# Four convolutions over eight images on one core: the diagonal layer rearranged, TensorE's loop over images written out

## The chip, the core and the metric

One core of a Trainium2 chip runs the whole program. It has a matrix engine (TensorE), a vector engine (VectorE), a scalar engine (ScalarE), GpSimd (POOL) and SyncE (SP); the last two issue most of the DMAs. The metric is the time of one execution on the device in microseconds. Before the change it was 3256.6 us, the median of three runs (3250.5 to 3259.43).

## The reference

The input x has shape (8, 16, 512, 512): eight images, sixteen channels, fp32. Four layers follow each other, each adding a convolution of the group-normalised input (8 groups of 2 channels, statistics over the whole image):

```
x = x + conv0(gn(x))   # 3x3, reflect padding; the weights are a softmax-weighted mix of 3 experts,
                       # weighted by the image's channel means: needs the statistics of raw x
x = x + conv1(gn(x))   # 3x3, circular (written with FFTs)
x = x + conv2(gn(x))   # 3x3, circular
x = x + conv3(gn(x))   # 5 taps on the diagonal: kernel = filter_w[..., None] * eye(5), zero padding 2
```

The images are independent. Within an image each layer needs the mean and variance of the whole result before it.

## The kernel before, in words

An image stays in SBUF through all four layers, in the tile `image` with 25 slots. A slot holds one unit: four rows of each of eight strips, 128 partitions by `K` = 4 blocks of 518 columns. There are 16 units an image. Each unit is computed in two half units (`n` = 0 to 31), and each half is evicted from PSUM by ScalarE in one piece of 128x1024. Normalisation is folded into the weights (`weights`, L746) and into one offset per channel, so that a layer's first matmul waits for the last statistics of the layer before.

**Square layers (layers 0 to 2).** `square_half` (L851 on) issues 24 matmuls (32 in layer 2) per half, each seen as two instructions in the trace. Half of them read the unit itself and half read a shifted copy, which two DMAs of SP (lower) and two of POOL (upper) make in a ring of three buffers, three units ahead (`next_rows`). The copies of `capture` serve the last unit. ScalarE evicts (`evict_half`), VectorE takes statistics (`half_statistics`), POOL writes the padding columns (`wrap_unit`).

**Diagonal layer (layer 3).** `diagonal_half` issues 16 matmuls per half, in the order of units `ORDER` = 0, 15, 14, ... 1 (a `turn` is one unit); three PSUM buffers (`TURNS`) let TensorE be three halves ahead of ScalarE. ScalarE writes the result to one of three stage buffers (`out_half`), SP stores it, 1 MB a turn, and ScalarE waits on `x_out` before it uses the buffer again. POOL first writes the columns beyond the border in all 16 units (`level_unit`). The first output column needs a separate small product: `edge_columns`, 160 instructions of one to 15 columns, after half `EDGE_AFTER` = 7. It reads column values from all units, so the loads of the next image wait for it (`edge_conv`), except that of the first unit of `ARRIVAL`.

**The next image.** Its raw units are loaded by POOL, one queue: five (`EARLY`) during layer 2 to spare slots, eleven (`ARRIVAL`) during the diagonal layer, each to the slot whose unit the diagonal layer has finished. VectorE takes raw statistics of each. After the diagonal layer comes the `head`: mean, variance, POOL's inverse root, routing logits, ScalarE's Exp, the mix of the experts and the weights of layer 0, with small TensorE products between (`raw_group_mean` L1014, `variance` L1021, `routing_logits` L1028, `flat_square` L982).

**Order of the work.** Each engine runs its own program, a loop over images (`Fori`) in the order in which the code stands; a semaphore wait holds everything behind it on that engine. Because the image number is a register there, each wait is three instructions: `to_reg`, a wait on `filled`, and the wait.

Of the kernel before, what the change touches and what calls it, by code (L numbers as in the profile page):

```python
# [12 lines left out]
RAW_SLOTS = (20, 21, 22, 23, 24, *range(6, UNITS), 19)  # L13
FIRST_SLOTS = (5, 4, 3, *(16, 17, 18) * 4)
# [31 lines left out]
EDGE_AFTER = 7  # L46
# [9 lines left out]
def build(nc, x, experts, w12, w3, eye_square, eye_diagonal, averages, small, inside, out, edges):  # L56
# [4 lines left out]
    with ctx:  # L61
# [23 lines left out]
        raw_stats = sb("raw_stats", [P, UNITS, K, 6])  # L85
        raw_mean = sb("raw_mean", [P, 1])
# [32 lines left out]
        edge_out = sem("edge_out")  # L119
        edge_conv = sem("edge_conv")  # L120
# [73 lines left out]
        def out_uses(b):  # L194
            return len(range(b, UNITS, STAGES))
# [32 lines left out]
        def stage_rows(turn):  # L228
            return slot_run(STAGE_SLOTS[turn % STAGES])[:, 0:K * W]
# [11 lines left out]
        def _(sp):  # L241
            def next_rows(img, layer, u):
# [9 lines left out]
                if layer == 0 and RING <= u < RING + STAGES:  # L252
                    with sp.If(img > 0):
                        level = sp.to_reg(img * (out_uses(u % STAGES) * DMA))
                        sp.wait_ge(filled, 1)
                        sp.wait_ge(x_out[u % STAGES], level)
# [8 lines left out]
            def first_rows(following, u):  # L265

                level = sp.to_reg(following * (LAYERS * HALVES) - HALVES + (2 * ORDER.index(FIRST_SLOTS[u] - 1) + 2))
# [21 lines left out]
            def store(img, turn):  # L289
# [5 lines left out]
                             stage_rows(turn)).then_inc(x_out[turn % STAGES], DMA)  # L295
# [40 lines left out]
        def _(pool):  # L336
# [41 lines left out]

            def load_after(img, u, layer, n):
# [13 lines left out]
            def next_rows(img, layer, u):  # L393
# [9 lines left out]
                if layer == 0 and RING <= u < RING + STAGES:  # L403
                    with pool.If(img > 0):
                        level = pool.to_reg(img * (out_uses(u % STAGES) * DMA))
                        pool.wait_ge(filled, 1)
                        pool.wait_ge(x_out[u % STAGES], level)
# [8 lines left out]
            def first_rows(following, u):  # L416

                level = pool.to_reg(following * (LAYERS * HALVES) - HALVES + (2 * ORDER.index(FIRST_SLOTS[u] - 1) + 2))
# [27 lines left out]
            pool.wait_ge(filled, 1)  # L446
            for u in (*EARLY, *ARRIVAL):
# [741 lines left out]
```

## Time and profile before

| | |
|---|---|
| median of three runs | 3256.6 us |
| profiled execution, its own time | 3256.17 us |
| its span | 3254.1 us |
| mean granted TensorE clock | 0.943 |
| TensorE matmuls busy | 2823.7 us (87%), 51470 instructions |
| weight loads busy | 1249.6 us (38%) |
| VectorE / ScalarE / POOL busy | 1487.4 (46%) / 1161.9 (36%) / 683.9 us (21%) |
| DMA moved | 687.57 MB, 211 GB/s in the mean |
| HBM | 136.95 MB read, 134.49 MB written |

Busy time of an engine is the sum of its instructions. A busy TensorE is not TensorE at its peak, since the ends of matmuls are modelled. In a timeline the bracket gives the idle time of the engine before a piece and what released it; "issue" means that the profile shows nothing that it waited for. A granted clock of 1 is 2.4 GHz, of 0.5 is 1.2 GHz.

### The profile page before, as it was taken

What the parts mean: (1) busy time and instruction counts of PE and PEld (TensorE: products, weight loads), DVE (VectorE), ACT (ScalarE), POOL (GpSimd) and SP (SyncE); (2) the same over time, 40 slices, a digit from 0 to 9 for tenths busy, and PEclk for the clock granted to TensorE, in tenths of its full rate; (3) what the DMA queues carried; (4) which work ended last, traced back from release to release, by engine and by line L of the source; (5) the groups of instructions that cost most, each with busy time, mean ns of one, the idle gap of its engine ahead of it and who ended that gap; (6) DMA issues with size and microseconds to landing.
All of it is one profiled execution on the core that took longest, in us unless ns stands there. A gap on an engine that the chain in (4) does not pass through costs nothing.

```text
span 3254.1 us, 124192 instructions
## 1 busy us (share of the span) xinstructions
PE 2823.7 (87%) x51470; PEld 1249.6 (38%) x51470; DVE 1487.4 (46%) x2696; ACT 1161.9 (36%) x1147; POOL 683.9 (21%) x2122
## 2 busy tenths in 40 slices
PE   1999869998699986999869998799987999879997
PEld 0354423343235542334324553233532335324443
DVE  5544345544455444554344544454534545345441
ACT  0432334423334333333333333333333333433334
POOL 2221212212122121221212222122121221212211
PEclk9999889999899998999889998899998999989999
DMA  7767488764877658777587675876758767687645
GB/s 262 211 189 194 150 322 208 194 189 164 314 193 206 201 181 300 186 191 211 191 285 184 184 227 196 276 184 180 222 226 261 185 177 207 265 247 185 168 125 209
DMA packets 115312, 687.57 MB, mean 211 GB/s; under 512 B 30976, under 2 KB 31616, under 8 KB 34048
## 3 DMA queue, kind: packets, MB, share of 16 engines
q0 software_dynamic: 56320, 339.54, 34.8%
q1 hardware_dynamic: 58368, 339.40, 34.0%
q8 instruction: 430, 7.05, 0.9%
q14 instruction: 194, 1.59, 0.1%
HBM read 136.95 MB, written 134.49 MB: 83 GB/s over the span
## 4 chain that ended last, share of the span: by engine, by line
PE 82%; DMA 7%; issue 6%; DVE 3%; ACT 1%; POOL 1%; DVEq 0%; SPq 0%; another core or an unknown queue 0%; ACTq 0%; POOLq 0%
PE psum L879 69%; PE psum L908 11%; DMA out<-image 5%; DMA image<-x 2%; ACT image L543 1%; DVE stats L652 1%; ACT image L519 1%; PE psum L925 0%; POOL root L372 0%; PE psum L1007 0%; PE psum L982 0%; DMA image<-image 0%; DVE square_w L746 0%; POOL image L448 0%; DVE agg L682 0%
## 5 line engine op out<-in xcount | busy, mean ns | idle before, releaser
L879 PE MATMUL psum<-image,square_w 64*32 64x512 f32 x40960 | 2270.3, 601 | 95.9 <-issue 55.8
L879 PEld LDWEIGHTS psum<-image,square_w 64*32 64x32 f32 x40960 | 1019.7, 108 | 1305.5 <-issue 1255.5
L527 ACT ACTIVATE image<-psum,square_offset 128x1024 f32<-128x1024 f32 x720 | 803.8, 1116 | 1513.1 <-PE psum L879 1328.0
L639 DVE BATCH_NORM_STATS2 stats<-image 128x6 f32<-128x512 f32 x720 | 499.4, 694 | 1073.6 <-ACT image L527 1067.4
L908 PE MATMUL psum<-image,diagonal_w 64*32 64x512 f32 x8192 | 502.2, 633 | 103.7 <-issue 75.0
L411 POOL DMA_DIRECT2D image<-image x360 | 177.7, 494 | 1590.9 <-PE psum L879 858.9
L640 DVE BATCH_NORM_STATS2 stats<-image 128x6 f32<-128x512 f32 x720 | 487.0, 676 | 0.0
L622 DVE BATCH_NORM_STATS2 raw_stats<-image 128x6 f32<-128x512 f32 x512 | 315.4, 680 | 340.0 <-DMA image<-x 326.4
L543 ACT ACTIVATE image<-psum,offset 128x1024 f32<-128x1024 f32 x232 | 251.3, 1113 | 372.0 <-DMA out<-image 154.6
L908 PEld LDWEIGHTS psum<-image,diagonal_w 64*32 64x32 f32 x8192 | 171.6, 111 | 406.6 <-issue 406.0
L413 POOL DMA_DIRECT2D image<-image x360 | 176.4, 490 | 20.4 <-issue 18.2
L377 POOL DMA_DIRECT2D image<-x x112 | 61.3, 547 | 310.1 <-PE psum L908 173.4
L350 POOL COPY image<-image 128x4 f32<-128x4 f32 (+1 forms) x256 | 52.2, 204 | 243.6 <-ACT image L527 195.1
L372 POOL TENSOR_TENSOR root<-var_eps,minus_half 128x1 f32<-128x1 f32 x32 | 17.9, 559 | 337.5 <-DVE var_eps L730 242.8
L1014 PE MATMUL psum<-agg,group_avg_sb 128*128 128x1 f32 x18 | 3.7, 273 | 70.2 <-DVE agg L710 70.2
L519 ACT ACTIVATE image<-psum,square_offset 128x512 f32<-128x512 f32 x48 | 33.0, 688 | 54.9 <-PE psum L879 54.9
L757 DVE SCALAR_TENSOR_TENSOR square_offset<-psum,mean 128x1 f32<-128x1 f32 x16 | 2.5, 159 | 106.7 <-PE psum L982 106.7
L351 POOL COPY image<-image 128x4 f32<-128x4 f32 x256 | 50.1, 196 | 0.0
L982 PE MATMUL psum<-raw_mean,square_w 64*32 64x1 f32 x216 | 4.5, 191 | 48.2 <-DVE square_w L746 48.2
L1003 PE MATMUL psum<-early_agg,group_avg_sb 128*128 128x2 f32 x48 | 8.5, 247 | 41.6 <-issue 41.6
L524 ACT ACTIVATE image<-psum,square_offset 128x512 f32<-128x512 f32 x48 | 33.0, 688 | 25.8 <-DVE stats L648 23.1
L648 DVE BATCH_NORM_STATS2 stats<-psum 128x6 f32<-128x512 f32 x48 | 33.5, 699 | 18.7 <-PE psum L879 18.3
(88 smaller groups left out, 576.1 us busy)
## 6 DMA issues: line engine op xcount, KB each, us to landing
image<-image SPq DMA_DIRECT2D x752, 259.0 KB, 5.2
image<-image POOLq DMA_DIRECT2D x744, 259.0 KB, 5.2
image<-x POOLq DMA_DIRECT2D x128, 1036.0 KB, 11.0
out<-image SPq DMA_DIRECT2D x128, 1024.0 KB, 12.2
image<-image SPq DMA_DIRECT2D x16, 194.2 KB, 5.4
image<-image POOLq DMA_DIRECT2D x16, 194.2 KB, 4.2
image<-image POOLq DMA_DIRECT2D x32, 64.8 KB, 4.6
image<-image SPq DMA_DIRECT2D x16, 64.8 KB, 6.3
```

Source lines behind the costliest of these rows:

```text
L350: nc.gpsimd.tensor_copy(edge(u, -wide, wide), edge(u, W - wide, wide))
L377: pool.dma_start(slot_run(native(0, u)), dram_unit(x, following, u)).then_inc(raw_in[u], DMA)
L411: pool.dma_start(rows_of(shifted(layer, u), SIDE, Q), rows_of(native(layer, u), SIDE + Q, Q)).then_inc(upper_in[ring_of(u)], DMA)
L413: pool.dma_start(rows_of(shifted(layer, u), SIDE + Q, Q), rows_of(native(layer, u + 1), SIDE, Q)).then_inc(upper_in[ring_of(u)], DMA)
L519: nc.scalar.activation(image[:, u, 2 * m, at:at + W], psum[:, n % 4, 0, :], ACT.Identity, bias=square_offset[:, :], scale=1.0).then_inc(fi ...
L527: nc.scalar.activation(image[:, u, 2 * m:2 * m + 2, at:at + W], psum[:, n % 4, :, :], ACT.Identity, bias=square_offset[:, :], scale=1.0).t ...
L543: nc.scalar.activation(stage_half(turn, 2 * m, 2), psum[:, n % TURNS, :, :].rearrange("p h w -> p (h w)"), ACT.Identity, bias=offset[:, 0: ...
L622: last = nc.vector.bn_stats(raw_stats[:, u, k, :], image[:, slot, k, PAD:PAD + W])
L639: nc.vector.bn_stats(stats[:, u, 2 * m, :], image[:, u, 2 * m, at:at + W])
L640: nc.vector.bn_stats(stats[:, u, 2 * m + 1, :], image[:, u, 2 * m + 1, at:at + W]).then_inc(stats_done, 1)
L879: last = nc.tensor.matmul(psum[Q * cg:Q * cg + Q, n % 4, h, :], *p[t], start=(t == 0), stop=(t == taps(layer) - 1), tile_position=(SIDE * ...
L908: last = nc.tensor.matmul(psum[Q * k:Q * k + Q, n % TURNS, h, :], diagonal_weights(from_h, block), image[SIDE * from_h:SIDE * from_h + SID ...
```

## The change

TensorE's loop over images becomes a Python loop, so that its instructions stand eight times in the program and all its waits are on constants, one instruction each. The other four engines keep their loops. In the diagonal layer:

- VectorE copies the six border columns of all units to `edge_taps` (the memory of `stats`) as soon as POOL has written them, and signals `edge_kept`. The edge product reads this copy; it moves from after half 7 to after half 21. The loads of the next image wait for `edge_kept`.
- Two units (`LATE`: 5 and 6) are not loaded in the diagonal layer but by POOL at the start of layer 0 of their own image, behind the copies of ring unit 3, once the last two stores have left slots 6 and 7.
- Units 5, 6 and 7 (`PEEKED`) are loaded once more, earlier, into spare slots in layers 1 and 2, only for their statistics. Unit 7's statistics thus don't wait for its load proper, which stays in the diagonal layer.
- The stage buffers are five: slots 16, 17 and 15 in rotation, and 6 and 7 for the last two turns. Slot 15 becomes free because raw unit 14 now goes to slot 18. ScalarE waits for `edge_kept` before it writes to slot 15 (half 6).
- The head's small products stand inside the layer: mean after half 26, variance after 27, logits after 29, weights and flat product after 31. Exp stands after ScalarE's half 30. `flat_diagonal` moves ahead of half 0. POOL's inverse root stands before the copies of ring unit 2.
- In the prologue the ring copies come after fourteen of the sixteen loads.

```diff
-RAW_SLOTS = (20, 21, 22, 23, 24, *range(6, UNITS), 19)
-FIRST_SLOTS = (5, 4, 3, *(16, 17, 18) * 4)
+RAW_SLOTS = (20, 21, 22, 23, 24, *range(6, UNITS - 1), 18, 19)
+FIRST_SLOTS = (5, 4, 3, *(16, 17, 15) * 4)
...
-STAGE_SLOTS = (16, 17, 18)
+STAGE_SLOTS = (16, 17, 15, 6, 7)
 STAGES = len(STAGE_SLOTS)
-EARLY = (0, 1, 2, 3, 4)
-EARLY_AT = (1, 3, 5, 7, 9)
-ARRIVAL = (15, 14, 13, 12, 11, 10, 9, 8, 7, 6, 5)
+TURN_STAGE = (0, 1, 0, 2, 1, 0, 2, 1, 0, 2, 1, 0, 2, 1, 3, 4)
+LATE = (5, 6)
+PEEKED = (5, 6, 7)
+PEEK_SLOTS = (20, 21, 23)
+PEEK_AT = ((1, 2), (1, 7), (2, 0))
+EARLY = (4, 2, 0, 1, 3)
+EARLY_AT = (1, 3, 5, 8, 10)
+ARRIVAL = (15, 14, 13, 12, 11, 10, 9, 8, 7)
+MEAN_AFTER, VARIANCE_AFTER, LOGITS_AFTER, FLAT_AFTER = 26, 27, 29, 31
...
-EDGE_AFTER = 7
+EDGE_AFTER = 21
+EDGE_TAPS = 6
...
+        edge_taps = stats
...
         def padded_level(img, layer, units):
-            return img * UNITS + (UNITS if layer == 0 and units > len(EARLY) else units)
+            if layer > 0:
+                return img * UNITS + units
+            return img * UNITS + (len(EARLY) if units <= len(EARLY) else UNITS - 1 if units == LATE[1] else UNITS)
...
+            sp.wait_ge(padded[0], UNITS - 2)
             for u in range(RING):
                 next_rows(0, 0, u)
...
+            def peek_next(img, j):
+
+                following = nc.s_assert_within(img + 1, 1, N_IMG - 1, skip_runtime_bounds_check_because="only images before the last come here")
+                level = pool.to_reg(conv_level(img, 0, HALVES - 1))
+                pool.wait_ge(filled, 1)
+                pool.wait_ge(conv_done, level)
+                pool.dma_start(slot_run(PEEK_SLOTS[j]), dram_unit(x, following, PEEKED[j])).then_inc(peeked[j], DMA)
...
+            def load_late(img, u):
+
+                b = STAGE_SLOTS.index(native(0, u))
+                level = pool.to_reg(img * (out_uses(b) * DMA))
+                pool.wait_ge(filled, 1)
+                pool.wait_ge(x_out[b], level)
+                pool.dma_start(slot_run(native(0, u)), dram_unit(x, img, u)).then_inc(raw_in[u], DMA)
...
+                        if layer == 0 and u in (1, 2):
+                            with pool.If(img > 0):
+                                reflect_raw(img, LATE[u - 1])
                         if u + RING < UNITS - 1:
                             next_rows(img, layer, u + RING)
+                        if layer == 0 and u == 0:
+                            with pool.If(img > 0):
+                                for late in LATE:
+                                    load_late(img, late)
...
-                    if n == 2:
+                    if n in (2, 3):
                         with pool.If(img < N_IMG - 1):
-                            load_after(img, ARRIVAL[0], LAST - 1, HALVES - 1)
+                            load_after(img, ARRIVAL[n - 2], LAST - 1, HALVES - 1)
...
-                    pool.wait_ge(edge_conv, level)
-                    for i, u in enumerate(ARRIVAL[1:]):
+                    pool.wait_ge(edge_kept, level)
+                    for i, u in enumerate(ARRIVAL[2:]):
                         load_after(img, u, LAST, 2 * ORDER.index(native(0, u) - 1) + 1)
-                        if i >= 2:
-                            reflect_raw(img + 1, ARRIVAL[i - 2])
-                    for u in range(RING):
-                        first_rows(img + 1, u)
+                        if i >= 1:
+                            reflect_raw(img + 1, ARRIVAL[i - 1])
+                    first_rows(img + 1, 0)
+                    first_rows(img + 1, 1)
+                inverse_root(layer_level(img + 1, 0))
+                with pool.If(img < N_IMG - 1):
                     for u in ARRIVAL[-3:]:
                         reflect_raw(img + 1, u)
-                inverse_root(layer_level(img + 1, 0))
+                    first_rows(img + 1, 2)
...
+                    if n == 2 * TURN_STAGE.index(2):
+                        level = act.to_reg(img + 1)
                         act.wait_ge(filled, 1)
...
+                        act.wait_ge(edge_kept, level)
                     out_half(img, n)
                     if n == EDGE_AFTER:
                         edge_halves(img)
...
+                    if n == LOGITS_AFTER + 1:
+                        level = act.to_reg(img + 2)
+                        act.wait_ge(filled, 1)
+                        act.wait_ge(top_done, level)
+                        nc.scalar.activation(expd[:, :], logits[:, :], ACT.Exp, bias=top[:, 1:2], scale=1.0,
+                                             accum_out=total[:, 0:1]).then_inc(exp_done, 1)
...
+                    if (layer, (n - 6) / 2) in PEEK_AT:
+                        with dve.If(img < N_IMG - 1):
+                            peek_statistics(img, PEEK_AT.index((layer, (n - 6) // 2)))
...
                 move_diagonal(img, n)
+                level = dve.to_reg(img * UNITS + UNITS)
+                dve.wait_ge(filled, 1)
+                dve.wait_ge(padded[LAST], level)
+                nc.vector.tensor_copy(edge_taps[:, :, :, :], image[:, 0:UNITS, :, 0:EDGE_TAPS]).then_inc(edge_kept, 1)
                 with dve.If(img < N_IMG - 1):
-                    for u in ARRIVAL:
+                    for u in ARRIVAL[:-1]:
                         next_statistics(img, u)
...
                 if n >= 4:
-                    level = pe.to_reg(evict_level(img, layer, n - 4))
-                    pe.wait_ge(filled, 1)
-                    pe.wait_ge(evicted, level)
+                    pe.wait_ge(evicted, evict_level(img, layer, n - 4))
...
-            with pe.Fori(0, N_IMG) as img:
-                level = pe.to_reg(out_level(img, -1))
-                pe.wait_ge(filled, 1)
-                pe.wait_ge(out_done, level)
+            for img in range(N_IMG):
+                pe.wait_ge(out_done, out_level(img, -1))
...
+                flat_diagonal()
                 for n in range(HALVES):
                     diagonal_half(img, n)
-                    if n == 0:
-                        flat_diagonal()
                     if n == EDGE_AFTER:
                         edge_columns(img)
-                raw_group_mean(img + 1)
-                variance(img + 1)
-                routing_logits(img + 1)
...
+                    if n == MEAN_AFTER:
+                        raw_group_mean(img + 1)
+                    if n == VARIANCE_AFTER:
+                        variance(img + 1)
+                    if n == LOGITS_AFTER:
+                        routing_logits(img + 1)
+                    if n == FLAT_AFTER:
+                        pe.wait_ge(weights_done, layer_level(img + 1, 0))
+                        flat_square(0)
```

## Rows read from the trace of the kernel before

**Rows 1.** The page: the chain that ended last, shares of the span by engine.

```profile
PE 82%; DMA 7%; issue 6%; DVE 3%; ACT 1%; POOL 1%; DVEq 0%; SPq 0%; another core or an unknown queue 0%; ACTq 0%; POOLq 0%
```

**Rows 2.** Timeline, TensorE, third image: start us, us, engine, line, operation, count [idle before].

```profile
1178.41 1.96 PE L908 MATMUL psum<-image,diagonal_w 64*32 64x512 f32 x16 [3.13 <-POOL image L365]
...
1195.73 1.37 PE L925 MATMUL psum<-image,diagonal_w 64*32 64x15 f32 x128
...
1200.62 0.27 PE L925 MATMUL psum<-image,diagonal_w 64*32 64x1 f32 x15 [3.06 <-issue]
...
1223.90 3.67 PE L908 MATMUL psum<-image,diagonal_w 64*32 64x512 f32 x64 [1.27 <-issue]
...
1254.46 1.95 PE L908 MATMUL psum<-image,diagonal_w 64*32 64x512 f32 x32 [1.75 <-issue]
...
1267.22 0.50 PE L982 MATMUL psum<-raw_mean,square_w 64*32 64x1 f32 x24 [5.48 <-DVE square_w L746]
1273.57 1.96 PE L879 MATMUL psum<-image,square_w 64*32 64x512 f32 x16 [5.85 <-issue]
```

**Rows 3.** The same view: diagonal start and next image, images one, five, seven.

```profile
376.34 1.96 PE L908 MATMUL psum<-image,diagonal_w 64*32 64x512 f32 x16 [3.14 <-POOL image L365]
...
474.90 5.98 PE L879 MATMUL psum<-image,square_w 64*32 64x512 f32 x49 [5.83 <-issue]
...
1980.64 1.96 PE L908 MATMUL psum<-image,diagonal_w 64*32 64x512 f32 x16 [3.13 <-POOL image L365]
...
2079.78 2.81 PE L879 MATMUL psum<-image,square_w 64*32 64x512 f32 x24 [7.08 <-issue]
...
2782.58 1.96 PE L908 MATMUL psum<-image,diagonal_w 64*32 64x512 f32 x16 [3.13 <-POOL image L365]
...
2875.98 4.41 PE L879 MATMUL psum<-image,square_w 64*32 64x512 f32 x40 [4.68 <-issue]
```

**Rows 4.** The same view, eighth image: its last 24 diagonal half units.

```profile
3201.11 43.06 PE L908 MATMUL psum<-image,diagonal_w 64*32 64x512 f32 x768
```

**Rows 5.** Windows: length, engines' busy us, granted clock, DMA share, GB/s.

```profile
430.00:440.00 10.00, 7.10 (x128) 2.41 (x112) 4.76 (x8) 3.94 (x5) 1.69 (x6) 1.00 1.01 425
1275.00:1285.00 10.00, 10.00 (x153) 3.13 (x145) 2.57 (x4) 2.72 (x3) 1.35 (x4) 0.78 0.15 34
1285.00:1295.00 10.00, 10.00 (x200) 3.39 (x192) 5.15 (x8) 4.16 (x5) 3.56 (x10) 1.00 0.88 230
```

**Rows 6.** Timeline, all engines, the head after the third image's diagonal layer.

```profile
1255.46 1.89 DVE L710 BATCH_NORM_AGGREGATE agg<-raw_stats 128x2 f32<-128x384 f32 x1
...
1261.45 2.12 ACT L543 ACTIVATE image<-psum,offset 128x1024 f32<-128x1024 f32 x2 [6.08 <-DMA out<-image]
...
1263.46 0.29 ACT L599 ACTIVATE expd<-logits,top 128x3 f32<-128x3 f32 x1
...
1266.65 0.42 DVE L746 SCALAR_TENSOR_TENSOR square_w<-mixed_w,scale,eye_sq 128x192 f32<-128x192 f32 x1
```

**Rows 7.** The page: instruction queue; DMA issues with KB each and us to landing.

```profile
q8 instruction: 430, 7.05, 0.9%
...
image<-image SPq DMA_DIRECT2D x752, 259.0 KB, 5.2
...
image<-x POOLq DMA_DIRECT2D x128, 1036.0 KB, 11.0
out<-image SPq DMA_DIRECT2D x128, 1024.0 KB, 12.2
```

**Rows 8.** The chain in order of time, then TensorE's timeline, fifth image, unit 5.

```profile
1697.51 8.74 DMA image<-image
...
1706.60 13.98 PE L879 MATMUL psum<-image,square_w 64*32 64x512 f32 x256 [0.57 <-DMA image<-image]
```

**Rows 9.** Timeline, VectorE, prologue: first and last stretch of raw statistics.

```profile
13.55 13.72 DVE L622 BATCH_NORM_STATS2 raw_stats<-image 128x6 f32<-128x512 f32 x23
...
61.11 2.48 DVE L622 BATCH_NORM_STATS2 raw_stats<-image 128x6 f32<-128x512 f32 x4 [1.61 <-DMA image<-x]
```

More of the change, by code:

```diff
@@ L119, in build @@
         edge_out = sem("edge_out")
+        edge_kept = sem("edge_kept")
+        peeked = [sem(f"peeked{v}") for v in PEEKED]
         edge_conv = sem("edge_conv")
@@ L194, in out_uses @@
         def out_uses(b):
-            return len(range(b, UNITS, STAGES))
+            return TURN_STAGE.count(b)
         def square_level(img, layer, unit):
@@ L251, in next_rows @@
                     sp.wait_ge(conv_done, level)
-                if layer == 0 and RING <= u < RING + STAGES:
+                if layer == 0 and RING <= u < 2 * RING:
                     with sp.If(img > 0):
-                        level = sp.to_reg(img * (out_uses(u % STAGES) * DMA))
+                        level = sp.to_reg(img * (out_uses(u % RING) * DMA))
                         sp.wait_ge(filled, 1)
-                        sp.wait_ge(x_out[u % STAGES], level)
+                        sp.wait_ge(x_out[u % RING], level)
                 level = sp.to_reg(padded_level(img, layer, u + 2))
@@ L294, in store @@
                 sp.dma_start(dram_unit(out, img, ORDER[turn]),
-                             stage_rows(turn)).then_inc(x_out[turn % STAGES], DMA)
+                             stage_rows(turn)).then_inc(x_out[TURN_STAGE[turn]], DMA)
             def store_edges(img):
@@ L402, in next_rows @@
                     pool.wait_ge(conv_done, level)
-                if layer == 0 and RING <= u < RING + STAGES:
+                if layer == 0 and RING <= u < 2 * RING:
                     with pool.If(img > 0):
-                        level = pool.to_reg(img * (out_uses(u % STAGES) * DMA))
+                        level = pool.to_reg(img * (out_uses(u % RING) * DMA))
                         pool.wait_ge(filled, 1)
-                        pool.wait_ge(x_out[u % STAGES], level)
+                        pool.wait_ge(x_out[u % RING], level)
                 level = pool.to_reg(padded_level(img, layer, u + 2))
@@ L446, in _ @@
             pool.wait_ge(filled, 1)
+            for u in (*EARLY, *ARRIVAL, *LATE):
+                pool.dma_start(slot_run(native(0, u)), dram_unit(x, 0, u)).then_inc(raw_in[u], DMA)
             for u in (*EARLY, *ARRIVAL):
-                pool.dma_start(slot_run(native(0, u)), dram_unit(x, 0, u)).then_inc(raw_in[u], DMA)
-            for u in EARLY:
                 reflect_raw(0, u)
@@ L452, in _ @@
                 next_rows(0, 0, u)
-            for u in ARRIVAL:
+            for u in LATE:
                 reflect_raw(0, u)
@@ L630, in next_statistics, with peek_statistics @@
                 raw_statistics(u, native(0, u))
+            def peek_statistics(img, j):
+                level = dve.to_reg(img * DMA + DMA)
+                dve.wait_ge(filled, 1)
+                dve.wait_ge(peeked[j], level)
+                raw_statistics(PEEKED[j], PEEK_SLOTS[j])
             def half_statistics(img, layer, n):
```

141 lines of the change are left out of this document (54 added, 87 removed).

## The prediction

> **What bounds the kernel now.** I read the page first, for the chain of waits [rows 1]: TensorE carries 82% of the span, the queues 7%, and 6% is "issue", time for which the profile names no releaser. So this is a kernel bound by TensorE with holes in its stream, and the question is where they are. TensorE's own timeline then gives one image exactly [rows 2]. In the third image the diagonal layer begins at 1178.41 (call it T). Eight half units, the edge columns (1195.73), then from 1223.90 a strict pace: 3.67 us of matmuls, 1.27 us idle. It ends at 1254.46 + 1.95 = 1256.41 (T+78.0). Then come the small matmuls of the head, and the next image's first square matmul at 1273.57 (T+95.2), 17.2 us after the last diagonal one; the last 5.85 us of these are "issue". The same stretch, diagonal start to next image, in images one, five and seven [rows 3]: 474.90-376.34 = 98.6, 2079.78-1980.64 = 99.1, 2875.98-2782.58 = 93.4. With the third, the mean is 96.6 us; there are seven such stretches. The eighth image has no loads beside it: its last 24 halves take 43.06 us [rows 4], 1.79 us each, with no idle. So what stretches the others is not TensorE. In 430:440 the queues are busy all the time at 425 GB/s [rows 5], and ScalarE waits for stores (6.08 us before 1261.45) [rows 6]. The diagonal layer's second half is bound by DMA, its tail by the chain of the head, the image's turn by whatever the 5.85 us are.
>
> **The change, part by part.** Four terms.
>
> (1) *TensorE's program written out.* The loop's end lies between the flat matmuls (1267.22) and 1273.57 [rows 2]. All data for unit 0 is there: its copies wait for the diagonal turn 12 at the latest, over 20 us before, and such a copy lands in 5.2 us [rows 7]. Other images: 5.83, 7.08, 4.68 us [rows 3]. I read it as the jump back: the sequencer has to fetch the loop's head. The rows also show that the loop never saved fetching: the instruction queue moved 7.05 MB [rows 7], about 64 bytes for each of the 102,940 TensorE instructions, all eight passes. So writing out adds no traffic, and removes about 5.8 us seven times; bounds 0 (something else waits there) and 7. The three-instruction waits become one; each stood in the sequencer ahead of a wait that was longer, so I give them nothing (bounds 0 and 5 us in all).
> The Trainium skill (Runtime: NRT & Kernel Launch, Instruction fetch mechanics) says that a taken branch outside the fetched window stalls on fetching the target, which fits the 5.85 us; the same section says that sequential fetching hides behind the issue of instructions. The trace disagrees with the second: in the middle of a run of one-column edge matmuls stands a hole of 3.06 us with "issue" (before 1200.62 [rows 2]), every image. By the page it would be 0 us; I keep 3.
>
> (2) *The head inside the layer.* Today from the last matmul at 1256.41 to the flat ones at 1267.2 plus 0.5: 11.3 us; with (1) 17.2. Afterwards statistics end with unit 8, whose load is issued after n = 17. The mean, variance and logits matmuls fall behind n = 26, 27, 29. What stays outside: Exp comes after the eviction of n = 30, whose matmuls end 1.8 us before the layer's end; eviction 1.1 us, so Exp starts about 0.5 us before the layer's end. From Exp to the end of the weights is 1266.65 + 0.42 - 1263.46 = 3.6 us [rows 6], flat 0.6, start 0.2. Gap: 4 us instead of 17.2. If the statistics or POOL's root (now behind the copies of ring unit 1) are 2 us late it is 6; 3 if all is early. ScalarE, VectorE, POOL and SP keep their loops and their own jumps; they have until the first eviction, some 5.5 us (at the half clock) after the image's start, and SP and POOL until unit 0 is done, 8 us after it. This covers a jump of the length in (1), but barely on VectorE, where lateness is absorbed later (it is idle near half of the square layers). The clock drop stays: after the hole the granted clock in 1275:1285 is 0.78, from 1285 it is 1.00 [rows 5], and a gap of 4 us may still drop it, so I count no gain there (3 us an image if it did not drop).
>
> (3) *The diagonal layer's data.* DMA work now: 16 stores and 11 loads of 1.05 MB, at 425 GB/s 2.5 us each, and 12 ring copies of 0.26 MB at about 260 GB/s (230 at a share of 0.88 [rows 5]), 1 us each: 79.5 us. After: 9 loads, 74.5 us. More important is when. Now only one load goes early and ten wait for the edge matmuls (T+23). The copy of edge taps (one VectorE copy of 128x384, never seen here; an aggregation of 128x384 is 1.89 us [rows 6], so 0.4 to 1.9, take 0.6) comes behind POOL's sixteen level units, about T+12; ScalarE needs it only at n = 6, about T+14. So no wait there; were it 2 us later, nothing, because TensorE is three halves ahead only at n = 9. Loads then go by turn from T+17.7 (n = 7) to n = 19. Now the sum for ScalarE: evicting turn 13 needs store 10 down. Ahead of it lie 11 stores, 9 loads and half of ring unit 0's copies, 52 us; 12.5 us of that is done when the queues fill at about T+19, so 39.5 are left: T+58.5. The same sum on the old kernel for turn 15 (store 12; 13 stores, 11 loads, 8 copies = 68; 12.5 done at T+30) gives T+85.5, where the trace has 1261.45 = T+83 [rows 6]. It holds within 3 us. Turns 14 and 15 have buffers of their own (slots 6 and 7), so after turn 13's first eviction at about T+60 three halves remain, 3 x 1.79 + 1.2: the layer ends at T+67. TensorE's floor is the eighth image: 32 x 1.79 + 3 us of slow clock at the start (17.3 us for the first eight halves [rows 2]) + 5.3 for the edge columns = 65.6. So 67, bounds 65.6 and 73 (queues full earlier, or the edge columns' fetch, now in the full phase, costing more than the slack hides).
> Stretch: 67 + 4 = 71 against 96.6: 25.6 x 7 = 179 us.
>
> (4) *What moves elsewhere.* Three peeks in layers 1 and 2 are one load at a time, 2.5 us, where a ring copy has 10 us from issue to need and takes 5.2 [rows 7]: nothing. VectorE's 2.5 us each go into its idle half. Two late loads land in layer 0. They sit on POOL behind ring unit 3 (about 9 us after the image's start), and on the last stores: total DMA work ends at about T+77, 6 us after the start. Units 5 and 6 arrive at 15 and 17.5 us, unit 4's ring copies land at 22 where TensorE wants them at 23.6; unit 5's at about 28.2 against 28.7. Even now this place has no slack: in the fifth image a copy for unit 5 took 8.74 us and TensorE waited 0.57 us for it [rows 8]. I take 1 us an image (0 to 4): -7 us. Prologue: VectorE's statistics are 16 x 2.5 = 40 us of work but run from 13.55 to 63.6, 10 us longer [rows 9]; the ring copies stood among the loads and now come behind fourteen of them. Twelve copies of 1 us: gain 0 to 10, take 6. End: the last diagonal matmul is 9.9 us before the end; with the head inside the last store (about 7 us) ends it: 3 us.
>
> Sum: 179 - 7 + 6 + 3 = 181. The profiled execution took 3256.2 us (span 3254.1), as good as the median of 3256.6: 3256 - 181 = 3075 us.
>
> **Rivals.**
> - *TensorE's floor.* The queues don't bound it, diagonal 65.6, gap 3, clock kept at some starts, no stall in layer 0, prologue 10: 7 x (96.6 - 68.6) = 196, 7 of slow clock, 10 and the end's 3 make 216: 3040 us. For: five buffers and loads from T+1. Against: 52 us of DMA ahead of turn 13. Chance 0.18.
> - *The queues stay the bound.* Diagonal 73, gap 6, layer 0 stalls 4 us an image: 7 x (96.6 - 79 - 4) = 95, and 5 from the prologue and the end: 100, 3156 us. For: 5 us of DMA work is all that leaves the layer, the rest is only moved to where 0.88 is already taken [rows 5]. Chance 0.14.
> - *Only the jump goes.* Head and diagonal find new waits, 7 x 5.8 = 41: 3215 us. For it only the tightness of the head's chain. 0.03.
> - *No change* (within 0.3%, about 10 us, what a measurement of this kernel can tell): 0.02.
> - *Slower: the late loads.* Unit 4's copies wait for a load that waits for the previous image's last store. If these stores drain slowly enough, TensorE stands at unit 4. Price: each us past 23.6 after the start counts seven times; to lose all of the gain (181/7) the copies must come 26 us late in each image, at 50 us. A store's landing of 12.2 us and a load's of 11.0 in the median [rows 7] after the last eviction still give only 30 or so. Ends at 3270 or more if it decides. 0.03.
> - Forecast 0.60.
>
> The Trainium skill's page on TensorE (TensorE: Matmul & The Clock Gate, Part 1: The HAM clock gate) says that an idle array falls to the 1.2 GHz state and warms again under load; the rows agree (0.78 in 1275:1285), and by it alone a shorter gap could win up to 3 us an image, which stands inside the first rival.
>
> Faster 0.95, same 0.02, slower 0.03. The range reaches from just under the floor to two thirds of the way to the queues' case: 3035 to 3130.
>
> **What would show it.** The hole before each image's first matmul near 4 us with VectorE's weights, not "issue", as its end: (1) and (2). A diagonal layer of 66 to 68 us with the pace of 4.9 us a turn only in its middle: (3). Idle of 1 us or less at units 4 to 6 of layer 0 behind "DMA image<-image" or POOL's reflection: (4). First square matmul at 69 rather than 74.9. I am wrong if the holes at the image's turn remain at 5 us with "issue", if the pace of 4.9 us lasts to the last turn, or if unit 4 or 5 waits several us.

## The result and the profile after

The changed kernel runs in 3178.3 us (median of four runs, 3168.9 to 3191.6) against 3258.0 us before: a ratio of 0.976, 95% interval 0.974 to 0.978. It is faster by about 80 us, not by the 181 forecast; 3178 lies outside the range (3035 to 3130), nearer to the rival "the queues stay the bound" (3156). The profiled execution is the longest of the four (3191.6 us, span 3189.9, clock 0.953); a second profile of the same kernel has a span of 3167.6, and I use both where they differ.

The page's chain of waits of the changed kernel answers [rows 1]:

```profile
PE 75%; DMA 14%; issue 3%; SPq 3%; DVE 2%; ACT 2%; POOL 1%; DVEq 0%; POOLq 0%; ACTq 0%
```

"Issue" fell from 6% to 3%, TensorE from 82 to 75%, but DMA rose from 7 to 14% and SP's queue to 3%. TensorE's timeline of the third image's diagonal layer (answer to [rows 2]):

```profile
1158.50 0.23 PE L1042 MATMUL psum<-mean,diagonal_w 64*32 64x1 f32 x4 [2.91 <-DVE diagonal_w L819]
...
1205.70 1.76 PE L990 MATMUL psum<-stats,diagonal_w 64*32 64x15 f32 x160
...
1211.73 10.49 PE L973 MATMUL psum<-image,diagonal_w 64*32 64x512 f32 x157 [3.34 <-issue]
...
1235.35 0.37 PE L1035 MATMUL psum<-raw_mean,square_w 64*32 64x1 f32 x24 [3.12 <-DVE square_w L819]
1235.66 4.90 PE L944 MATMUL psum<-image,square_w 64*32 64x512 f32 x56
```

From the diagonal layer's start (here its flat product, at 1158.50) to the next image there are 77.2 us, where [rows 2] had 95.2. The turn is 3.1 us of waiting for VectorE's weights plus 0.3; the hole with "issue" is gone. Another stands in or just behind the edge product at half 21: 3.34 us here, 0.7 to 4.0 in the seven images that have a next one, 2.4 in the mean.

The square layers show what the gain was lost to. One row of the groups of instructions for each kernel (busy, mean ns | idle before, by releaser), before and after:

```profile
L879 PE MATMUL psum<-image,square_w 64*32 64x512 f32 x40960 | 2270.3, 601 | 95.9 <-issue 55.8 <-DVE square_w L746 39.5 <-DMA image<-image 0.6
```

```profile
L944 PE MATMUL psum<-image,square_w 64*32 64x512 f32 x40960 | 2296.0, 605 | 131.7 <-DMA image<-image 76.2 <-DVE square_w L819 43.1 <-POOL image L358 12.3
```

The square matmuls now wait 88.5 us for ring copies and border columns (0.6 before), and are themselves 26 us longer, for each long hole is followed by slow clock: behind one of 8.22 us in the seventh image the granted clock was 0.50 for 4.5 us and 1.00 later, and the ten half units behind a hole of 3.8 to 8.2 us took 28.4 to 29.0 us, without one 26.0.

Mean lengths from the timelines, us. The labels are those of the experiments below. Layer 0 is the mean of images two to eight; layer 1, D and turn are means of images one to seven. D is the diagonal layer from TensorE's first instruction in it, the turn here is the time from D's end to the next image's first square matmul, and the sum is D + turn + layer 0.

| kernel | median | layer 0 | layer 1 | D | turn | sum |
|---|---|---|---|---|---|---|
| before | 3258 | 85.2 | 85.6 | 79.5 | 17.4 | 182.1 |
| changed, first profile | 3178 | 95.4 | 92.1 | 72.1 | 3.4 | 170.9 |
| changed, second profile | 3176 | 93.7 | 91.3 | 71.9 | 3.4 | 169.0 |
| out_only | 3180 | 85.8 | 85.1 | 75.6 | 12.0 | 173.4 |
| loop_kept | 3254 | 91.8 | 90.3 | 72.9 | 11.9 | 176.6 |
| no_late | 3116 | 86.7 | 90.7 | 71.9 | 3.4 | 162.0 |
| no_peek | 3145 | 95.7 | 84.8 | 72.1 | 3.4 | 171.2 |
| peek_quarters | 3151 | 94.8 | 85.5 | 72.3 | 3.3 | 170.4 |
| sp_pool_out | 3170 | 95.3 | 89.9 | 72.3 | 3.4 | 171.0 |
| loads_kept | 3179 | 85.9 | 90.6 | 76.0 | 8.8 | 170.7 |
| head_behind | 3200 | 93.6 | 90.9 | 70.4 | 8.8 | 172.8 |
| no_extra_loads | 3154 | 85.5 | 85.1 | 76.1 | 10.2 | 171.8 |
| quarters_out | 3166 | 95.5 | 87.0 | 71.9 | 3.4 | 170.8 |
| quarters_loads_kept | 3154 | 84.8 | 86.9 | 75.7 | 8.8 | 169.3 |
| before_three_out | 3170 | 84.2 | 85.6 | 75.5 | 11.9 | 171.6 |
| quarters_edge7 | 3162 | 95.3 | 85.3 | 72.8 | 3.4 | 171.5 |
| quarters_early | 3143 | 85.6 | 85.4 | 76.0 | 8.8 | 170.4 |

The first profile's span is 64 us shorter than before: prologue -12 (first square matmul at 62.8 instead of 74.9), sum -11.2 x 7 = -78, layer 1 +6.5 x 7 = +46, the 24 turns between layers -7, layer 2 -5, eighth diagonal layer and end -7.

### The profile page after: what moved, and what is told of

Its sections match the earlier page's. It is cut to its first block, busy times and chain, and to the rows that moved or that the text cites. A ratio compares the mean times of both kernels' runs of the same rounds, so it can differ in the third digit from the quotient of the medians.

```text
span 3189.9 us, 121610 instructions
## 1 busy us (share of the span) xinstructions
PE 2836.6 (89%) x51470; PEld 1267.5 (40%) x51470; DVE 1483.0 (46%) x2704; ACT 1161.7 (36%) x1147; POOL 699.6 (22%) x2143
## 3 DMA queue, kind: packets, MB, share of 16 engines
q8 instruction: 406, 6.65, 0.8%
## 4 chain that ended last, share of the span: by engine, by line
PE 75%; DMA 14%; issue 3%; SPq 3%; DVE 2%; ACT 2%; POOL 1%; DVEq 0%; POOLq 0%; ACTq 0%
PE psum L944 62%; PE psum L973 11%; DMA image<-image 7%; DMA out<-image 4%; DMA image<-x 3%; ACT image L598 1%; SPq L277 1%; SPq L309 1%; SPq L275 1%; DVE stats L722 1%; ACT image L574 1%; POOL root L388 0%; PE psum L990 0%; PE psum L1056 0%; SPq L293 0%
## 5 line engine op out<-in xcount | busy, mean ns | idle before, releaser
L944 PE MATMUL psum<-image,square_w 64*32 64x512 f32 x40960 | 2296.0, 605 | 131.7 <-DMA image<-image 76.2
L944 PEld LDWEIGHTS psum<-image,square_w 64*32 64x32 f32 x40960 | 1056.9, 108 | 1334.6 <-issue 1248.6
L973 PE MATMUL psum<-image,diagonal_w 64*32 64x512 f32 x8192 | 493.0, 620 | 44.5 <-ACT image L598 32.7
L973 PEld LDWEIGHTS psum<-image,diagonal_w 64*32 64x32 f32 x8192 | 159.9, 110 | 342.0 <-issue 255.8
L393 POOL DMA_DIRECT2D image<-x x98 | 54.4, 555 | 205.7 <-PE psum L973 102.9
L367 POOL COPY image<-image 128x4 f32<-128x4 f32 x256 | 50.5, 197 | 0.0
L357 POOL COPY image<-image 128x4 f32<-128x4 f32 x128 | 25.3, 198 | 98.8 <-DMA image<-x 98.8
## 6 DMA issues: line engine op xcount, KB each, us to landing
image<-x POOLq DMA_DIRECT2D x149, 1036.0 KB, 11.1
```

Source lines behind the costliest of these rows:

```text
L393: pool.dma_start(slot_run(native(0, u)), dram_unit(x, following, u)).then_inc(raw_in[u], DMA)
L944: last = nc.tensor.matmul(psum[Q * cg:Q * cg + Q, n % 4, h, :], *p[t], start=(t == 0), stop=(t == taps(layer) - 1), tile_position=(SIDE * ...
L973: last = nc.tensor.matmul(psum[Q * k:Q * k + Q, n % TURNS, h, :], diagonal_weights(from_h, block), image[SIDE * from_h:SIDE * from_h + SID ...
```

## The experiments

**The changed kernel again** (again): 

> The changed kernel itself, unaltered, as the measure for the others. Both theories: 3168 to 3192 us, ratio 0.976 to the kernel before.

Measured: 3175.6 us, ratio 0.9755 (0.9738 to 0.9771), as expected.

**The two halves apart.** First TensorE's program written out in the kernel before (out_only):

```diff
-            with pe.Fori(0, N_IMG) as img:
+            for img in range(N_IMG):
...
-                    level = pe.to_reg(evict_level(img, layer, n - 4))
-                    pe.wait_ge(filled, 1)
-                    pe.wait_ge(evicted, level)
+                    pe.wait_ge(evicted, evict_level(img, layer, n - 4))
```

> The kernel before with only TensorE's program written out, all waits on constants, nothing else changed. Theory of the jump: the 5.8 us hole at seven image starts goes, 7 x 5.8 = 41 us, plus about 0.3 us at each of the 24 layer turns, 7 us: 3205 to 3220 us. Rival (the hole is something else, as queues that still drain, or another engine's jump that shows behind TensorE's): the hole stays or the first ring copies come late, 3240 us or more.

Measured: 3179.9 us, ratio 0.9755 (0.9736 to 0.9774). The hole at the turn is gone, and the gain is 78 us, double my term and as much as the whole change gains. TensorE's timeline, third image:

```profile
1177.58 0.33 PE L913 MATMUL psum<-image,diagonal_w 64*32 64x1 f32 x32 [0.17 <-PE psum L913]
...
1247.14 0.50 PE L958 MATMUL psum<-raw_mean,square_w 64*32 64x1 f32 x24 [4.57 <-DVE square_w L746]
1247.47 13.07 PE L867 MATMUL psum<-image,square_w 64*32 64x512 f32 x192
```

Square matmuls follow the flat ones without a hole. Nor does this image's edge product have the hole of 3.06 us of [rows 2] any more. The product's idle time with "issue" in all eight images, before and in this kernel, by the groups of instructions:

```profile
L925 PE MATMUL psum<-image,diagonal_w 64*32 64x1 f32 (+2 forms) x1280 | 15.4, 184 | 25.6 <-issue 24.2 <-PE psum L925 1.4
```

```profile
L913 PE MATMUL psum<-image,diagonal_w 64*32 64x1 f32 (+2 forms) x1280 | 14.1, 183 | 5.5 <-issue 4.6 <-PE psum L913 0.4
```

Two images of out_only have a hole of 1.56 and 1.70 us just behind the product instead; counting these, the edge holes shrank by some 16 us in all.

So about 38 us of the gain are the turns (17.4 to 12.0), 27 the diagonal layers (79.5 to 75.6: the edge holes, and probably the slow clock after them), 7 the turns between layers (6.2, 6.4, 6.3 us became 5.8, 5.9, 6.2). At those there is no jump, and only the waits went from three instructions to one: 0.1 to 0.5 us each. The other 5 us that each turn lost are thus the jump's.

The traces show what these holes contain. TensorE's instructions arrive in blocks of 16 KB on the instruction queue (430 blocks, 7.05 MB before; 406, 6.65 MB written out). In each of the seven holes at the turn, in the kernel before, such a block starts 1.4 to 4.1 us into the hole and is down 2.1 to 2.2 us before the hole ends; in each of the eight holes of the edge product one starts 0.5 to 0.7 us in and is down 1.4 to 1.6 us before the end. At the turn the end follows the block at a constant distance, however long the hole. By all that the trace shows, both kinds are waits for instructions. In the loop the edge hole is the same in each image (3.0 to 3.1 us); written out it varies (0 to 2.3 us). Why it shrank is open.

Then the rest of the change with TensorE's loop kept (loop_kept): `until(semaphore, value)` for every wait, that is `to_reg`, the wait on `filled`, and the wait, and `Fori`.

> The changed kernel with TensorE's loop and register waits kept, all the rest of the change in. If the two parts simply add: 3178 + 41 + 7 = 3226 us. If the jump's hole only hid the late loads (they have 5.8 us more before unit 4 wants them), layer 0 stalls less and the kernel loses only about half: 3195 to 3205 us.

Measured: 3253.7 us, ratio 0.9986 (0.9963 to 1.0009). Neither expectation: the redone diagonal layer by itself gains nothing. Its first square matmul comes 11 us earlier and diagonal layer and turn are 12 us shorter in seven images, 95 us together; layers 0 and 1 give back 79 us of that and layer 2 another 14 (115.4 us instead of 113.6 in eight images). The jump costs more here (third image):

```profile
1251.71 0.37 PE L1041 MATMUL psum<-raw_mean,square_w 64*32 64x1 f32 x24 [3.21 <-DVE square_w L819]
1260.70 9.85 PE L950 MATMUL psum<-image,square_w 64*32 64x512 f32 x128 [8.63 <-issue]
```

Windows over this hole and over the kernel before's (columns as in [rows 5]):

```profile
1252.00:1261.00 9.00, 0.37 (x17) 0.26 (x16) 0.32 (x2) 0.00 (x0) 0.00 (x0) 0.54 0.98 332
```

```profile
1268.00:1274.00 6.00, 0.43 (x8) 0.26 (x16) 0.17 (x2) 0.00 (x0) 0.00 (x0) 0.50 0.56 216
```

The seven holes are 8.0 to 8.8 us with the queues 0.95 to 1.00 taken; before they were 5.8 to 7.4 us with 0.50 to 0.64 in six images. The block of instructions starts later here, 4.0 to 5.6 us into the hole, and is again down 2.1 to 2.5 us before its end. This suggests that the fetch stands in line with the data. But the seventh hole of the kernel before, ahead of the eighth image, speaks against it: it is the shortest (4.68 us), with the queues 0.85 taken. So what delays the block stays open.

**The late loads taken out** (no_late):

```diff
                 pool.wait_ge(x_out[b], level)
-                pool.dma_start(slot_run(native(0, u)), dram_unit(x, img, u)).then_inc(raw_in[u], DMA)
```

> The changed kernel without the two late loads of units 5 and 6 (the wait for the last two stores and the border columns stay, so layer 0 reads stale units). Theory that the late loads stall layer 0: its seven lengths go from 97.1 to about 87 us and the kernel gains 50 to 70 us: 3110 to 3130 us. Rival, that ring unit 3's copies are late by themselves (SP's own jump and its full queue of stores after it): only the part of units 4 and 5 goes, 4 us an image stay, 3140 to 3160 us.

Measured: 3116.2 us, ratio 0.956 (0.9545 to 0.9579). Layer 0 falls to 86.7 us: the late loads cost 60 us. How they do is shown by the changed kernel's timeline after the second image's start (450.4), with POOL, SP and TensorE in one list:

```profile
461.71 0.57 SPq L275 DMA_DIRECT2D image<-image  x1
...
463.29 0.56 POOL L416 DMA_DIRECT2D image<-x  x1 [3.69 <-DMA out<-image]
...
471.86 6.66 PE L944 MATMUL psum<-image,square_w 64*32 64x512 f32 x96 [4.09 <-DMA image<-image]
...
473.31 0.19 POOL L357 COPY image<-image 128x4 f32<-128x4 f32 x1 [4.65 <-DMA image<-x]
...
473.72 0.51 SPq L275 DMA_DIRECT2D image<-image  x1
...
482.32 8.24 PE L944 MATMUL psum<-image,square_w 64*32 64x512 f32 x96 [3.80 <-DMA image<-image]
```

Load 5 waits for the store of turn 14 until 12.9 us after the start (I had some 9) and takes 10 us. Unit 4's copies need unit 5's rows, so they go out at 23.3 us, where I had them landed at 22. That is the second hole, 3.80 us, at unit 4. The first, 4.09 us, is at unit 3, before any unit that is loaded late. Its copies are issued by SP at 9.3 to 11.9 us in the seven images (7.8 to 8.9 before), and the second of them takes 9.3 to 12.9 us to land. In no_late they are issued as late (9.9 to 12.4), but it takes 5.7 to 7.4: so the loads also hold up copies that don't wait for them, by what they take of the queues' time.

**The early loads.** Without them (no_peek; the loads' line out, statistics taken from the slots as they are): 

> The changed kernel without the three early loads of units 5, 6 and 7; VectorE takes the same number of statistics from what lies in the slots. Theory that the early loads hold up the ring copies of layers 1: layer 1 goes from 94 to 85.5 us in seven images, 50 to 60 us in all, 3120 us. Rival, that VectorE's extra statistics or TensorE's own fetching make the holes in layer 1: nothing changes, 3177 us.

Measured: 3144.6 us, ratio 0.964 (0.9617 to 0.9661). Layer 1 falls to 84.8, no hole: they cost 31 us, which I had put at nothing. In the changed kernel a load goes out at 174.50, POOL's first copy for unit 6 behind it at 177.55, and TensorE stands still ahead of unit 6 until 190.67:

```profile
174.50 0.56 POOL L401 DMA_DIRECT2D image<-x  x1 [0.44 <-issue]
177.55 0.50 POOL L450 DMA_DIRECT2D image<-image  x1 [2.48 <-PE psum L944]
...
190.67 27.69 PE L944 MATMUL psum<-image,square_w 64*32 64x512 f32 x480 [3.57 <-DMA image<-image]
```

The window over that stretch (columns as in [rows 5]) has the queues full, at 1.01:

```profile
180.00:190.00 10.00, 7.10 (x136) 3.65 (x120) 6.72 (x11) 3.94 (x4) 2.60 (x8) 1.00 1.01 258
```

It isn't the place in POOL's queue that delays the copies. SP's, on a queue without this load, are as late. Issues with KB each and us to landing, first in layer 1 of the first image before the change (165 to 250 us), then for this load and what was issued in the 4.5 us after it:

```profile
image<-image SPq DMA_DIRECT2D x31, 259.0 KB, 4.1
image<-image POOLq DMA_DIRECT2D x29, 259.0 KB, 5.0
```

```profile
image<-x POOLq DMA_DIRECT2D x1, 1036.0 KB, 12.3
image<-image SPq DMA_DIRECT2D x2, 259.0 KB, 10.4
image<-image POOLq DMA_DIRECT2D x2, 259.0 KB, 10.7
```

Over the fourteen early loads of layer 1 the four copies behind each took 9.6 us in the mean, SP's and POOL's alike (4.6 and 5.4 before the change). What they share is the time of the 16 DMA engines.

The same loads in four pieces (peek_quarters), in layer 1 one piece per unit, and the statistics after the last:

```diff
-PEEK_AT = ((1, 2), (1, 7), (2, 0))
+PEEK_AT = ((1, 5), (1, 10), (2, 0))
+PEEK_PIECE_AT = {**{(1, 1 + k): ((0, k),) for k in range(4)}, **{(1, 6 + k): ((1, k),) for k in range(4)}, (2, 0): tuple((2, k) for k in range(4))}
...
-                pool.dma_start(slot_run(PEEK_SLOTS[j]), dram_unit(x, following, PEEKED[j])).then_inc(peeked[j], DMA)
+                pool.dma_start(slot_run(PEEK_SLOTS[j])[:, k * WP:(k + 1) * WP], dram_unit(x, following, PEEKED[j])[:, k * WP:(k + 1) * WP]).then_inc(peeked[j], DMA)
```

> The changed kernel with the same early loads in four pieces of 0.26 MB each, a piece per unit, statistics after the last. Theory that a load of 1 MB in POOL's queue stands in line before the copies behind it: no hole over 1 us in layer 1, 3120 to 3130 us, as without the loads. Rival, that what counts is the bytes moved while the queues have 0.77 of their time taken: the holes get smaller but stay, 3150 to 3165 us.

Measured: 3151.0 us, ratio 0.967 (0.9649 to 0.9687). Layer 1 is at 85.5 without a hole, so not the bytes but their coming in one block delays the copies. The edit both cuts the load and spreads it over four units, some 20 us; four pieces issued together were not tried in layer 1, so which of the two does it is not shown. The turn from layer 1 to 2 is 7.0 us here and 5.8 in no_peek; over seven images that is what is missing to no_peek's 3144.6.

**SP's and POOL's loops written out** (sp_pool_out: `for img in range(N_IMG)` for both `Fori`, waits on constants): 

> The changed kernel with SP's and POOL's programs written out as well. Theory that SP's jump (5.75 us without work in the second image's start) makes ring unit 3's copies late: this first hole of layer 0 (4.1, 3.8, 5.8 us) goes, the later one for unit 4 stays because it waits for load 5: 20 to 30 us less, 3150 us. Rival, that both wait only for the drained stores: 3170 to 3177 us.

Measured: 3169.7 us, ratio 0.972 (0.9702 to 0.9735), 6 us less than the changed kernel, within the spread of the two (3163 to 3184 and 3169 to 3192). In the second image SP's copies for unit 3 go out 7.1 us after the image's start instead of 11.3, yet layer 0 stays at 95.3. SP's jump was not what mattered.

**Units 5 and 6 loaded in the diagonal layer** (loads_kept):

```diff
-STAGE_SLOTS = (16, 17, 15, 6, 7)
+STAGE_SLOTS = (17, 16, 15)
-TURN_STAGE = (0, 1, 0, 2, 1, 0, 2, 1, 0, 2, 1, 0, 2, 1, 3, 4)
-LATE = (5, 6)
+TURN_STAGE = (0, 1, 0, 2, 1, 0, 2, 1, 0, 2, 1, 0, 2, 1, 0, 2)
-ARRIVAL = (15, 14, 13, 12, 11, 10, 9, 8, 7)
+ARRIVAL = (15, 14, 13, 12, 11, 10, 9, 8, 7, 6, 5)
```

> The changed kernel without the late loads as such: units 5 and 6 are loaded in the diagonal layer after turns 11 and 10, as before the change, and the last two turns use the three stage buffers in rotation; early statistics, head inside and the copied edge taps stay. Theory that layer 0 stalls because a load waits for a store and a copy for the load: layer 0 falls to 88 us, the diagonal layer grows by 2 to 5 us, 3120 to 3145 us. Rival, that the same 12 us of DMA work spill over the image's turn whatever their order: layer 0 stays at 93 us or more and the kernel at 3175 us.

Measured: 3179.3 us, ratio 0.9753 (0.9737 to 0.9769). The layers follow the theory, the time the rival: layer 0 is clean (85.9), but diagonal layer and turn are 9.3 us longer, so that the time is that of the whole change. ScalarE's timeline at the second turn shows the new wait, ahead of Exp:

```profile
843.68 1.11 ACT L582 ACTIVATE image<-psum,offset 128x1024 f32<-128x1024 f32 x1 [7.55 <-DMA out<-image]
844.69 0.28 ACT L646 ACTIVATE expd<-logits,top 128x3 f32<-128x3 f32 x1
```

**The head behind the layer** (head_behind): `MEAN_AFTER, VARIANCE_AFTER, LOGITS_AFTER, FLAT_AFTER = 31, 31, 31, 31`, Exp after half 31. 

> The changed kernel with the head's four products and Exp behind half 31 again. If the head's chain were worth what the prediction gave it, the turn grows from 3.4 to 12 us in seven images and the kernel by 60 us: 3236 us. Theory after the first experiments, that what comes before the image's turn is DMA work left over, which layer 0 pays if the turn does not: layer 0 falls from 94 to about 88 us, and the kernel grows by 15 to 25 us only: 3190 to 3200 us.

Measured: 3200.1 us, ratio 0.982 (0.9791 to 0.9855). The head inside the layer is worth 3.5 us an image. I had expected layer 0 to fall to 88 us when the turn grows by 5.4; it stays at 93.6. So its holes are not only a matter of when the image starts.

**Combinations.** Quarters with SP and POOL written out (quarters_out): 

> The changed kernel with the early loads in quarters and SP's and POOL's programs written out. If the two gains (27 and 6 to 8 us) add: 3143 us. Rival, that written-out programs of SP and POOL only move the same holes: 3151 us.

Measured: 3165.6 us, ratio 0.972 (0.9696 to 0.9753), worse than the quarters alone by 15 us. SP's ring copies take 6.4 us to land in the median there, 5.4 with the loops; why, is open.

Quarters, SP and POOL written out, units 5 and 6 in the diagonal layer (quarters_loads_kept): 

> Quarters, SP and POOL written out, and units 5 and 6 loaded in the diagonal layer with three stage buffers. If layer 0's and layer 1's holes can be had out separately: 3179 - 27 - 7 = 3145 us. Rival, that with the turn bound by the stores the written-out programs give nothing: 3152 us. Either way within 10 us of the version with the late loads, if the left-over DMA work is what both pay for.

Measured: 3153.5 us, ratio 0.969 (0.9661 to 0.9723), as the rival had it.

The kernel before with all three programs written out (before_three_out): 

> The kernel before with TensorE's, SP's and POOL's programs written out. SP and POOL jump while the head runs, with 17 us to spare before ring unit 3: no gain over TensorE's alone, 3175 to 3182 us. Rival, that each engine's jump and its register waits cost on the way: 3165 us or less.

Measured: 3169.8 us, ratio 0.974 (0.9713 to 0.9767), 10 us less than out_only, between the two expectations; the intervals overlap, so a gain over TensorE's program alone isn't shown.

**Without moved or repeated loads** (no_extra_loads: loads_kept with `PEEKED = ()` and the head as in head_behind, statistics of all eleven in the layer): 

> The changed kernel without any of the moved or repeated loads: eleven loads in the diagonal layer as before the change, no early ones, head behind half 31 with all statistics in the layer. What stays of the redone diagonal layer is the edge copy, the slots, the second load at its start and the prologue. Theory that the queues' work over diagonal layer and layer 0 sets the time, so that early statistics and a head inside only pay where layer 0 has room: layers 0 and 1 at 85 us, turn 10 to 12, 3150 to 3160 us, better than the whole change. Rival, that the head inside and the late loads are worth something by themselves: 3180 us or more.

Measured: 3153.6 us, ratio 0.968 (0.9664 to 0.970). TensorE's program written out with no more than the edge copy, the slots and the prologue beats the whole change by 22 us. Against out_only it gains 26 us: the first square matmul comes at 63.3 instead of 77.3, and the sum is 1.6 us shorter an image.

**The edge product early, with quarters** (quarters_edge7: `EDGE_AFTER = 7`): 

> The version with early loads in quarters (3151 us) with the edge product after half 7 instead of 21. There the queues are not yet full, so TensorE's fetch should not leave a hole (0.8 to 4.2 us at 21) and the slow clock after it goes. If TensorE binds the end of the diagonal layer: 3 us an image, 3130 us. If the left-over DMA work sets the time of diagonal layer and layer 0 together: the layer gets shorter and layer 0 longer by the same, 3148 to 3153 us.

Measured: 3162.1 us, ratio 0.9715 (0.9695 to 0.9734), 11 us worse than at 21, which neither expectation had. The hole did not go: six of the eight images have one of 1.5 to 3.2 us. And the layer, which waits for stores afterwards, is 0.5 us longer.

**The best** (quarters_early): loads_kept with quarters one to two units earlier, `PEEK_AT = ((1, 4), (1, 8), (2, 0))`, all loops but TensorE's kept. 

> Units 5 and 6 loaded in the diagonal layer, early loads in quarters one and two units earlier, so that VectorE's last extra statistics don't fall at the end of layer 1; SP and POOL keep their loops. Against the same with SP and POOL written out (3153.5 us) and the statistics late: if the 1 us longer turn from layer 1 to 2 was VectorE's, 7 us less, and if written-out SP and POOL programs lengthen the ring copies (6.3 against 5.4 us to landing), some 5 us more less: 3140 to 3147 us. Rival: no difference, 3152 us.

Measured: 3143.1 us, ratio 0.965 (0.9632 to 0.9666): 33 us less than the changed kernel, 114 less than before. The group row shows that the holes are out of the square layers:

```profile
L930 PE MATMUL psum<-image,square_w 64*32 64x512 f32 x40960 | 2267.9, 600 | 48.6 <-DVE square_w L805 43.1 <-DMA image<-image 4.3 <-issue 1.0
```

The turn from layer 1 to 2 is back at 6.0 us.

## Why the prediction was wrong, step by step

- **Step (4), what moves elsewhere: the step that failed.** I put the three early loads at nothing and the two late ones at 1 us an image. Layer 1 became 6.5 us longer and layer 0 10.2 (7.7 of holes, the rest slow clock): 46 + 71 = 117 us instead of 7 (40 + 60 in the second profile). Leaving the loads out gives 60 us back (no_late) and 31 (no_peek). I had named the wait for the late loads, even as the slower rival, and read its margin of 1.6 and 0.5 us at units 4 and 5 as room; but its terms were durations on free queues. The previous image's last store lands 11.1 to 16.7 us after the start, where I had 6, and a late load then takes 8 to 14 us. For the early loads I compared a load's 2.5 us on free queues with 10 us of slack. In that layer the ring copies alone take 0.78 of the queues' time (kernel before, 175 to 245 us); there a load took 9.1 to 13.9 us, and the copies issued behind it, on both queues, 9.6 instead of some 5.
- **Step (3), the diagonal layer: the second miss.** Forecast 67, measured 72.1. I had the queues decide the end, with turn 13 waiting for a store until T+58.5 and only three halves of TensorE behind it. The pace of 4.9 us a turn came, but only up to half 20 (1189.16 to 1203.96 in the third image, 31 to 45 us after the start); from there on hardly a turn waits for a store, and TensorE runs its own length to the end. What it loses to the queues in the middle it doesn't catch up, so the two add, where I had taken the longer one. The eighth image, with no load beside it and no hole, takes 62.7 us; to this come 4.6 us of waits for ScalarE and 2.4 of the hole at the edge product. The rest, 2.4 us, I haven't divided; the head's three products and slow clock are in it (0.51 in the 3.3 us after the third image's hole). I had let the queues cover the edge hole; at half 21 it is bare.
- **Step (2), the head.** Turn 3.4 us, forecast 4: right. What it is worth is another matter: head_behind has a turn 5.4 us longer and loses 25 us, not 7 x 5.4 = 38, for its diagonal layer is 1.6 us shorter.
- **Step (1), writing out.** The 5.8 us at the turn was right, and the jump is its cause; that no traffic is added was right too (6.65 MB of instructions, 7.05 before). The term was too small: the edge product's holes and the shorter waits between layers made it 78 us. I had seen the edge hole, called it fetching and kept its 3 us; most of it went. The Trainium skill (Runtime: NRT & Kernel Launch, Instruction fetch mechanics) calls runtime control flow expensive and full unrolling preferable. The runs agree: out_only gains 78 us, about half of it at the jump.
- **Prologue.** 12 us instead of 6, beyond the upper bound of 10: VectorE's statistics run almost without a stop (13.60 to 52.2).
- **Together.** 181 forecast; step (4) took 110 of it and step (3) 35, and the turns, the prologue, the turns between layers, layer 2 and the end gave 28 back: 64 in this profile, 80 in the median. So the rearranged diagonal layer, as the change has it, did not make the kernel faster: with TensorE's loop kept, all the rest is worth 4 us (loop_kept), within the noise. The rival of 3156 us was the nearest in number, and its reason, that the queues' work is only moved to where they are already taken, was the right one; but its gap of 6 us was 3.4 and its stalls of 4 us in layer 0 were 10.

What the table shows beyond the steps: the sum of diagonal layer, turn and layer 0 is 169 to 173 us in all versions with TensorE written out but one, however their work is ordered; only no_late, two loads less in layer 0, brings 162. A gain in one of the three parts came back as a loss in another. That the queues' work sets this sum is what fits; it isn't proved, since head_behind and quarters_edge7 did not trade as that theory said, and which copy or store holds up layer 0 in them is open.

## What to carry to other kernels

Price a moved transfer by the share of the queues that is still free where it lands, and by the short copies with a deadline that are under way beside it, on whatever queue they were issued, not by its bytes at full rate; where the queues are nearly full, bring it in pieces spread over time. Before crediting a shorter stage, look at what the queues still owe when it ends, and measure the stages as one sum. And time the written-out program of the bounding engine by itself: here it was the whole gain.

## What the runs showed of the hardware

A loop's jump on TensorE left 4.7 to 7.4 us of standing still in the kernel before, and 8.0 to 8.8 in loop_kept, where the queues were 0.95 to 1.00 taken; a 16 KB block of instructions landed 2.1 to 2.5 us before each of these holes ended. Straight code has such holes too: 3.0 to 3.1 us in the 320 short instructions of the edge product, eight times, and where they fall changes with the code around them. A 1 MB load into nearly full queues made 0.26 MB copies on its own and on the other queue take 9.6 us instead of 4.6 and 5.4; brought in four pieces over four units it left none of the holes of up to 5.4 us.
